# One of the five payload products of a sorting turn made by GpSimd instead of VectorE

## The chip, the cores and the metric

The kernel runs on one core of one Trainium2 chip. The metric is the device time of one execution in microseconds (us). Before the change, three executions took 6367.40, 6364.41 and 6361.51 us; the median is 6364.41 us. One more execution was recorded by the hardware profiler and took 6368.02 us.

## The reference

Two graph layers run on 12500 nodes with 32 features and 400000 edges that are sorted by destination. The first is a weighted Laplacian, the second a relational layer with attention. Before each, the node rows are normalised and clipped at zero.

```python
# layer 0
diff = u[col] - u[row]
laplacian = segment_sum(weights[:, None] * diff, row, num_segments=N)
# layer 1
msg = einsum('eb,ebo->eo', w_comp[etype], einsum('ei,bio->ebo', h[src], weight))
a = tanh(relu(sum(x_hat * y_hat, -1) / sqrt(32)))       # x_hat, y_hat: linear in h[src], h[dst]
nei = segment_sum(a[:, None] * msg, dst, num_segments=N)
```

In layer 0 `row` is the source of an edge, so its sums go to nodes in an order that the edges do not have. The kernel sorts the edges into buckets of source nodes for that layer.

## The kernel before, in words

The 400000 edges are 125 turns of 3200: 25 columns (TS) of 128 partitions. The kernel has four parts. A preparation loads and casts the edge lists. The sorting stage (the subject here) takes one turn after another and puts each edge of a turn into one of 36 buckets of nodes and, in its bucket, into one of 128 slots. The bucket stage goes through the 36 buckets and sums layer 0. The message stage goes through the 125 turns again and computes layer 1; its source rows are gathered by GpSimd (`gather_turn`, line 827), 25 indirect DMAs a turn.

There are no tile pools: every wait is written by hand. Each engine has its own program, and it executes its instructions in the order in which they stand. A semaphore is a counter that `then_inc` raises when an instruction is complete, and `wait_ge` holds the engine until it has reached a value. The programs of a turn in the sorting stage are these.

- ScalarE, `list_turn` (line 989): `base_copy` and `cum_copy` take counts of the next turn out of PSUM; `pair_lists` (line 982) writes `list_now` of the turn after that, which holds the bucket number and five payload values of each edge, each twice side by side; `dst_copy` and `slot_copies` (lines 978, 979) take the results out.
- TensorE, `list_turn` (line 1255): `count_buckets` (line 1225) and `rank_edges` (lines 1235, 1237) for the next turn, then `turn_dst`, and `fill_slots` (line 1251) for this turn: 25 matmuls of `slot_hot` by `pay_hot`, 180 columns wide, which move the five payloads into their slots.
- VectorE, `list_turn` (line 1627), for turn i: `picks` (line 1629), the one-hot of the buckets of turn i + 1 (`bucket_hots`, line 1615), the reduction of `picks` to ranks (line 1635), a wait for the fill of turn i - 1, payload product 0 of turn i + 1 (line 1623), the rank written twice (line 1640), the one-hot of the slots `slot_hot` (line 1642), and payload products 1 to 4 of turn i + 1 (line 1623). A payload product multiplies `bucket_hot` by one payload value of each edge: 128 partitions by 900 bf16 elements, two inputs in SBUF, output in SBUF.
- SyncE, `list_moves`: one load and one store a turn.
- GpSimd has nothing to do in this stage. Its program writes some constants, waits for stores of the preparation (lines 775 to 779: `s_h0d`, `s_wst`, `s_tails`, `s_tst`), among them a store of zeros into `window_sums` (line 587, semaphore `s_wst`), and then waits for `s_flag`, which comes when the sorting stage is over.

`bucket_hot`, `list_now` and `pay_hot` have two buffers, one for even and one for odd turns; `slot_hot` has one. The turns run in a hardware loop of pairs, with the last turn written out behind it.

Of the kernel before, what the change touches and what calls it, by code (L numbers as in the profile page):

```python
# [5 lines left out]
ALU = mybir.AluOpType  # L6
# [7 lines left out]
P = 128  # L14
TS = 25
# [5 lines left out]
ONE = 1  # L21
# [61 lines left out]
def gnn_kernel(nc, x, src, dst, edge_type_86, edge_weight, L1_gnn_weight, L1_gnn_w_comp,  # L83
# [5 lines left out]
    S = E // SE  # L89
# [14 lines left out]
    PAIRS = (S - 2) // 2  # L104
# [6 lines left out]
    NBP = NB + NB % 2  # L111
    PAYS = 5
# [37 lines left out]
    with ExitStack() as ctx:  # L150
# [3 lines left out]
        def sem(name):  # L154
            return ctx.enter_context(nc.semaphore(name))
# [147 lines left out]
        def in_lists(name, shape, dt=F32):  # L303
            return list_time.enter_context(nc.sbuf_tensor(name, shape, dt))

        pay_cols = in_lists("pay_cols", [P, LISTED, TS, S], BF16)
        list_now = in_lists("list_now", [P, 2, LISTED, TS, 2], BF16)
        slot_no = in_lists("slot_no", [P, SLOTS], BF16)
        earlier = in_lists("earlier", [P, P], BF16)
        later_chunks = in_lists("later_chunks", [P, 2 * TS - 1], BF16)  # L310
        lists16 = sq_space[:].bitcast(BF16)[:, 0:4 * TS * NBP].rearrange("p (c t b) -> p c t b", c=4, b=NBP)
        bucket_hot, cum_sb, picks = lists16[:, 0:2], lists16[:, 2], lists16[:, 3]
# [8 lines left out]
        pay_hot = hot_space[:, 0:2 * TS * PAYS * NBP].rearrange("p (c t j b) -> p c t j b", c=2, j=PAYS, b=NBP)  # L321
# [111 lines left out]
        s_hot = sem("bucket_hots_ready")  # L433
# [3 lines left out]
        s_cumc = sem("bucket_ranks_copied")  # L437
        s_listed = sem("edge_lists_paired")
        s_payhot = sem("payload_hots_ready")
        s_picked = sem("bucket_ranks_picked")  # L440
        s_ranked = sem("slot_ranks_ready")
        s_slot = sem("slot_hots_ready")
        s_permuted = sem("slots_filled")
# [23 lines left out]
        s_gate = sem("pool_gate")  # L467
# [286 lines left out]
        def _(pool):  # L754
# [72 lines left out]
            def gather_turn(i):  # L827
# [4 lines left out]
                for p, (a, e) in enumerate(GROUPS):  # L832
                    for t in range(a, e):
                        nc.gpsimd.indirect_dma_start(  # L834
                            rows_x[:, i.b, t, 0:F], None, h1_dram,
                            bass.IndirectOffsetOnAxis(ap=idx[:, i.b, t:t + 1], axis=0)).then_inc(s_gotx[i.b][p], 16)

            pool.wait_ge(s_flag, 1)
            unfit = pool.value_load(flag[0:1, 0:1], min_val=0, max_val=4 * P)
            with pool.If(unfit != 0):  # L840
# [45 lines left out]
        def _(act):  # L886
# [95 lines left out]
            def pair_lists(i):  # L982

                act.wait_ge(s_payhot, i + 1)
                act.sem_inc(s_agate, 1)
                nc.scalar.copy(list_now[:, i.b, :, :, :].rearrange("p j t c -> p (j t) c"),
                               pay_cols[:, :, :, i.ds()].rearrange("p j t s -> p (j t s)").unsqueeze(2).broadcast_to([P, LISTED * TS, 2])).then_inc(s_listed, 1)

            def list_turn(i, after, later):
                if after is not None:  # L990
                    base_copy(after)
                    cum_copy(after)
                if later is not None:
                    pair_lists(later)
                dst_copy(i)
                slot_copies(i)
# [49 lines left out]

            act.wait_ge(s_lists, 4)
            pair_lists(Turn(0))
            pair_lists(Turn(1))
            base_copy(Turn(0))  # L1050
            cum_copy(Turn(0))
# [99 lines left out]
        def _(pe):  # L1151
# [94 lines left out]
            def fill_slots(i):  # L1246

                pe.wait_ge(s_payhot, i + (1 + 2))
                pe.wait_ge(s_slot, i + (1 + ONE))
                for t in range(TS):  # L1250
                    ins = nc.tensor.matmul(pay_ps[:, 0:PAYS * NBP], slot_hot[:, t, :], pay_hot[:, i.b, t, :, :].rearrange("p j b -> p (j b)"),  # L1251
                                           start=t == 0, stop=t == TS - 1)
                ins.then_inc(s_permuted, 1)

            def list_turn(i, after):
                if after is not None:
                    count_buckets(after)
                    rank_edges(after)
                turn_dst(i)
                fill_slots(i)  # L1260
# [196 lines left out]
            with pe.Else():  # L1457
# [7 lines left out]
                for q in range(7):  # L1465
                    k = 5 if q < 6 else 2
# [20 lines left out]
        def _(dve):  # L1487
# [121 lines left out]
            dve.wait_ge(s_split, 4)  # L1609
            steps.done(nc.vector.memset(cum_sb, 0.0))  # L1610

            def bucket_hots(i):

                dve.wait_ge(s_listed, i + 1)
                nc.vector.tensor_tensor(bucket_hot[:, i.b, :, :].rearrange("p t (b c) -> p t b c", c=2),
                                        list_now[:, i.b, PAYS, :, :].unsqueeze(2).broadcast_to([P, TS, NBP // 2, 2]),
                                        bucket_no[:].rearrange("p (b c) -> p b c", c=2).unsqueeze(1).broadcast_to([P, TS, NBP // 2, 2]),
                                        ALU.is_equal).then_inc(s_hot, 1)

            def payload_hot(i, j):  # L1620
                if j == 0:
                    dve.wait_ge(s_hot, i + 1)
                return nc.vector.tensor_tensor(pay_hot[:, i.b, :, j, :].rearrange("p t (b c) -> p t b c", c=2),  # L1623
                                               bucket_hot[:, i.b, :, :].rearrange("p t (b c) -> p t b c", c=2),
                                               list_now[:, i.b, j, :, :].unsqueeze(2).broadcast_to([P, TS, NBP // 2, 2]), ALU.mult)

            def list_turn(i, after):
                dve.wait_ge(s_cumc, i + (1 + ONE))
                nc.vector.tensor_tensor(picks, bucket_hot[:, i.b, :, :], cum_sb, ALU.mult).then_inc(s_picked, 1)  # L1629
                if after is not None:  # L1630
                    bucket_hots(after)
                dve.wait_ge(s_picked, i + (1 + ONE))
                rank = ranks_of[:, i.ds(), :].rearrange("p s t -> p (s t)")
                with nc.allow_low_precision(reason="one rank and zeros"):
                    nc.vector.tensor_reduce(rank, picks, AX_X, ALU.add).then_inc(s_ranked, 1)  # L1635
                dve.wait_ge(s_permuted, i + ONE)
                if after is not None:
                    payload_hot(after, 0)
                dve.wait_ge(s_ranked, i * 2 + 1)
                nc.vector.tensor_scalar(rank_now[:], rank.unsqueeze(2).broadcast_to([P, TS, 2]), 0.0, None, ALU.max).then_inc(s_ranked, 1)  # L1640
                dve.wait_ge(s_ranked, i * 2 + 2)
                nc.vector.tensor_tensor(slot_hot.rearrange("p t (q c) -> p t q c", c=2),  # L1642
                                        slot_no[:].rearrange("p (q c) -> p q c", c=2).unsqueeze(1).broadcast_to([P, TS, SLOTS // 2, 2]),
                                        rank_now[:].unsqueeze(2).broadcast_to([P, TS, SLOTS // 2, 2]), ALU.is_equal).then_inc(s_slot, 1)
                if after is not None:
                    for j in range(1, PAYS - 1):
                        payload_hot(after, j)
                    payload_hot(after, PAYS - 1).then_inc(s_payhot, 1)

            dve.sem_inc(s_lists, 1)  # L1650
            bucket_hots(Turn(0))
            for j in range(PAYS - 1):
                payload_hot(Turn(0), j)
            payload_hot(Turn(0), PAYS - 1).then_inc(s_payhot, 1)
            with dve.Fori(0, PAIRS) as k:
                for b in range(2):
                    list_turn(Turn(k, b), Turn(k, b + 1))
            for i in range(2 * PAIRS, S):
                list_turn(Turn(i), Turn(i + 1) if i + 1 < S else None)
# [301 lines left out]
            with dve.Else():  # L1961
# [11 lines left out]
                for q in range(7):  # L1973
                    k = 5 if q < 6 else 2
# [68 lines left out]
```

## Time and profile before

| | |
|---|---|
| median of three executions | 6364.41 us |
| profiled execution | 6368.02 us |
| its span | 6366.0 us |
| VectorE busy | 4358.6 us (68%) |
| TensorE matmul busy | 4262.4 us (67%) |
| TensorE weight load busy | 3146.1 us (49%) |
| GpSimd busy | 2987.7 us (47%) |
| ScalarE busy | 1532.1 us (24%) |

The span is the time from the first to the last instruction of the record; the execution's own time is 2.0 us more. The span in 40 equal slices of 159 us each, with each digit the busy share of a slice in tenths and PEclk the clock granted to TensorE in tenths of its full speed:

```
PE   4777767888888866666666666666666666666665
DVE  7999999999999985555555555555555555555554
ACT  3333326666666640000000000000000000000000
POOL 0000000000000007777777777777777777777775
PEclk8889889999999986666666666666666666666666
```

The sorting stage lies in slices 1 to 6 (up to about 940 us), the bucket stage in slices 6 to 15, and the message stage behind it. In the rows, PE is TensorE's matmul, PEld its weight load, DVE is VectorE, ACT ScalarE, POOL GpSimd, SPq the queue of SyncE. `hot_space` holds both `pay_hot` and `slot_hot`, and `sq_space` holds `bucket_hot`, `cum_sb` and `picks`. L1623 is line 1623.

### The profile page before, as it was taken

To read this page: it belongs to the slowest core of one execution; us is meant where nothing else is said; L and a number is where in the kernel's file an instruction comes from. 1 tells how busy PE (TensorE), PEld (TensorE's weight loads), DVE (VectorE), ACT (ScalarE), POOL (GpSimd) and SP (SyncE) were. 2 spreads that over 40 slices of the span, in tenths; PEclk is the share of its full clock that TensorE was granted. 3 is DMA by queue.
4 is the path that set the end of the run, shared out by engine and by line. 5 is a ranking of instruction groups with operands and counts; after the bars stand their busy time and mean duration, and the time that the engine had idled before them with its cause. 6 is when DMAs were issued, how large, how long until landed. Compare 5 with 4: busy or idle time off the path is not lost.

```text
span 6366.0 us, 157320 instructions
## 1 busy us (share of the span) xinstructions
PE 4262.4 (67%) x60498; PEld 3146.1 (49%) x60498; DVE 4358.6 (68%) x6046; ACT 1532.1 (24%) x6647; POOL 2987.7 (47%) x3143
## 2 busy tenths in 40 slices
PE   4777767888888866666666666666666666666665
PEld 3666656666666644444444444444444444444443
DVE  7999999999999985555555555555555555555554
ACT  3333326666666640000000000000000000000000
POOL 0000000000000007777777777777777777777775
PEclk8889889999999986666666666666666666666666
DMA  4000002233332321000000000000000000000001
GB/s 99 5 5 5 5 26 102 108 108 108 109 108 108 108 90 29 14 14 14 14 14 14 15 14 14 14 14 14 14 14 14 14 14 14 14 14 14 15 14 32
DMA packets 217937, 236.96 MB, mean 37 GB/s; under 512 B 138170, under 2 KB 188219, under 8 KB 216369
## 3 DMA queue, kind: packets, MB, share of 16 engines
q1 hardware_dynamic: 117891, 184.96, 9.0%
q0 software_dynamic: 100000, 51.40, 5.5%
q8 instruction: 27, 0.44, 0.0%
q14 instruction: 19, 0.16, 0.0%
HBM read 218.16 MB, written 17.95 MB: 37 GB/s over the span
## 4 chain that ended last, share of the span: by engine, by line
POOL 43%; issue 29%; DVE 24%; PE 2%; DMA 1%; DVEq 1%; SPq 0%; POOLq 0%; ACT 0%; ACTq 0%
POOL rows_x L834 43%; DVE node_hot L1760 8%; DVE hot_space L1623 5%; DVE value L1751 2%; DVE value L1744 2%; DVE at_slot L1737 2%; DVE sq_space L1744 1%; DVE sq_space L1629 1%; DVE sq_space L1751 1%; DVE rank_now L1640 0%; DMA selectors<-in_edge_type_dram 0%; PE bank L1375 0%; DVE ranks_of L1635 0%; DVE coef_at L1828 0%; PE bank L1311 0%
## 5 line engine op out<-in xcount | busy, mean ns | idle before, releaser
L834 POOL DMA_INDIRECT rows_x<-h,idx x3125 | 2982.3, 954 | 1000.4 <-issue 990.1
L1311 PE MATMUL bank<-key_rows,ident 125*128 125x512 bf16 x1750 | 918.1, 551 | 690.8 <-DVE at_dst L1784 580.3
L1806 DVE TENSOR_TENSOR pair<-rows_x,bank 128x330 f32<-128x330 f32 x375 | 165.2, 442 | 1764.4 <-PE bank L1325 932.3
L858 POOL MEMSET rows_x<- 128x50 f32 x1 | 0.2, 188 | 2337.6 <-DMA lap_rows<-lap_out 2337.6
L1760 DVE TENSOR_TENSOR node_hot<-node_no,node_now 128x2436 bf16<-128x2436 bf16 (+1 forms) x648 | 1017.4, 1573 | 0.0
L1311 PEld LDWEIGHTS bank<-key_rows,ident 125*128 (+1 forms) x1750 | 220.0, 131 | 1379.8 <-DVE at_dst L1784 929.2
L1338 PE MATMUL bank<-coef_at,rows_x 128*32 128x119 f32 x6250 | 368.5, 404 | 711.9 <-DVE coef_at L1828 711.9
L1338 PEld LDWEIGHTS bank<-coef_at,rows_x 128*32 128x32 f32 x6250 | 317.3, 171 | 734.4 <-issue 731.6
L1069 ACT COPY z_sb<-bank 128x476 f32<-128x476 f32 x250 | 134.7, 539 | 2035.4 <-PE bank L1338 2035.0
L1284 PE MATMUL bank<-node_hot,value 128*99 128x348 bf16 x2988 | 521.7, 315 | 152.9 <-DVE node_hot L1760 152.9
L1784 DVE TENSOR_SCALAR at_type<-bank,part 86x512 bf16<-86x512 f32 x875 | 559.3, 684 | 83.1 <-PE bank L1311 61.1
L1020 ACT ACTIVATE value<-bank,value 128x32 f32<-128x32 f32 x2988 | 549.0, 355 | 151.9 <-PE bank L1271 151.5
L1784 DVE TENSOR_SCALAR at_dst<-bank,part 128x512 bf16<-128x512 f32 x875 | 560.0, 688 | 19.6 <-PE bank L1311 8.2
L1323 PE MATMUL bank<-rel_parts,at_type 86*128 86x49 bf16 x9375 | 536.6, 192 | 1.7 <-DMA u_window<-u_parts 1.7
L1325 PE MATMUL bank<-u_window,at_dst 128*128 128x33 bf16 x9375 | 529.6, 182 | 0.0
L1323 PEld LDWEIGHTS bank<-rel_parts,at_type 86*128 86x128 bf16 x9375 | 481.0, 100 | 44.8 <-issue 44.8
L1325 PEld LDWEIGHTS bank<-u_window,at_dst 128*128 128x128 bf16 x9375 | 495.8, 101 | 0.0
L1350 PE MATMUL bank<-wblock,z_sb 128*49 128x128 f32 x4250 | 491.4, 274 | 0.7 <-ACT z_sb L1069 0.7
L1284 PEld LDWEIGHTS bank<-node_hot,value 128*99 128x99 bf16 x2988 | 345.0, 126 | 286.0 <-DVE node_hot L1760 235.5
L1350 PEld LDWEIGHTS bank<-wblock,z_sb 128*49 128x49 f32 x4250 | 459.5, 124 | 5.4 <-issue 1.1
L1828 DVE TENSOR_TENSOR coef_at<-coef,bank 128x2975 f32<-128x2975 f32 x125 | 406.7, 3254 | 15.6
L1251 PE MATMUL bank<-hot_space 128*128 128x180 bf16 x3125 | 341.1, 279 | 104.3 <-DVE hot_space L1642 103.7
(199 smaller groups left out, 5655.6 us busy)
## 6 DMA issues: line engine op xcount, KB each, us to landing
at_slot<-slot_rows SPq DMA_DIRECT2D x180, 672.0 KB, 3.9
rows_x<-h,idx POOLq DMA_INDIRECT x3125, 2.4
at_slot<-slot_rows SPq DMA_DIRECT2D x36, 640.0 KB, 3.8
h<-hn SPq DMA_DIRECT2D x2, 1568.0 KB, 7.0
u_window<-u_parts SPq DMA_DIRECT2D x125, 24.8 KB, 1.7
windows<-h_parts SPq DMA_DIRECT2D x125, 24.0 KB, 1.7
u_parts<-u_parts_sb SPq DMA_DIRECT2D x1, 2425.5 KB, 7.7
h_parts<-windows SPq DMA_DIRECT2D x1, 2352.0 KB, 7.4
```

Of the source, the lines that this page charges most:

```text
L834: nc.gpsimd.indirect_dma_start(rows_x[:, i.b, t, 0:F], None, h1_dram, bass.IndirectOffsetOnAxis(ap=idx[:, i.b, t:t + 1], axis=0)).then_inc ...
L1020: ins = nc.scalar.mul(v[:, j, 0, 0:F], pick_ps[q % 2][j // 16][:, j % 16 * F:(j % 16 + 1) * F], v[:, j, 0, F:M1])
L1251: ins = nc.tensor.matmul(pay_ps[:, 0:PAYS * NBP], slot_hot[:, t, :], pay_hot[:, i.b, t, :, :].rearrange("p j b -> p (j b)"), start=t == 0, ...
L1284: ins = nc.tensor.matmul(lap_ps[0:PARTS, 0:BN], value_high[q % 3][:, j, :, 1], node_hot[:, r, j - r * RUN, :], start=a + j == 0, stop=a + ...
L1311: nc.tensor.matmul(spread_ps[n % 2][0:rows, 0:e - a], ident16[0:S, i.ds()].broadcast_to([S, rows]), key_rows[0:S, q, a:e], start=True, sto ...
L1323: nc.tensor.matmul(uv_ps[p][:, o:o + MS], types_t, rel_parts[:, q, :], start=q == 0, stop=False)
L1325: ins = nc.tensor.matmul(uv_ps[p][:, o:o + M1], keys, u_window[:, i.b, q * M1:(q + 1) * M1], start=False, stop=q == 2)
L1338: ins = nc.tensor.matmul(z_ps[c // 4][j * F:(j + 1) * F, (c % 4) * ZC:(c % 4 + 1) * ZC], rows_x[:, i.b, t, 0:F], coef_at[:, t, :, :].rearr ...
L1350: ins = nc.tensor.matmul(r_ps[0:KD * KD, 0:P], z_sb[:, b, :, :].rearrange("p c d -> p (c d)"), wblock[:, b, :], start=b == 0, stop=b == KB ...
L1760: nc.vector.tensor_tensor(node_hot[:, r, 0:n, :].rearrange("p s (m c) -> p s m c", c=2), node_no[:].rearrange("p (m c) -> p m c", c=2).uns ...
L1784: nc.vector.tensor_scalar(to[:, i.b, a:e], spread_ps[n % 2][0:rows, 0:e - a], part[0:rows, 0:1], None, ALU.is_equal).then_inc(s_compared, 1)
L1828: nc.vector.tensor_tensor(coef_at[:], coef[:].unsqueeze(3).broadcast_to([P, TS, KB, KD]), rank_hot.unsqueeze(2).broadcast_to([P, TS, KB, K ...
```

## The change

Payload product 4 of every turn (`PAYS - 1`) leaves VectorE's program and is made by a new function in GpSimd's program, `last_payload_hot`, with the same operands and the same output. It is called for all 125 turns, ahead of the wait for `s_flag` and behind the waits of lines 775 to 779. It waits until the bucket one-hot of its turn is ready (`s_hot`) and until the fill of two turns before is complete (`s_permuted`), since that fill reads the buffer of `pay_hot` that it writes.

A new semaphore, `s_payhot2`, counts these products. Three places wait for it. `fill_slots` on TensorE waits for the product of its own turn. `pair_lists` on ScalarE waits until the product that read its `list_now` buffer is complete. `bucket_hots` on VectorE, which writes turn i + 1, waits for the product of turn i - 1, which read the same buffer of `bucket_hot`. The other products, their places and their order stay.

```diff
+            def last_payload_hot(i):
+                pool.wait_ge(s_hot, i + 1)
+                pool.sem_inc(s_gate, 1)
+                if i.whole is not None or i.n:
+                    pool.wait_ge(s_permuted, i + (ONE - 1))
+                    pool.sem_inc(s_gate, 1)
+                nc.gpsimd.tensor_tensor(pay_hot[:, i.b, :, PAYS - 1, :].rearrange("p t (b c) -> p t b c", c=2),
+                                        bucket_hot[:, i.b, :, :].rearrange("p t (b c) -> p t b c", c=2),
+                                        list_now[:, i.b, PAYS - 1, :, :].unsqueeze(2).broadcast_to([P, TS, NBP // 2, 2]),
+                                        ALU.mult).then_inc(s_payhot2, 1)
+            pool.sem_inc(s_payhot2, 2)
+            last_payload_hot(Turn(0))
+            with pool.Fori(0, PAIRS) as k:
+                for b in range(2):
+                    last_payload_hot(Turn(k, b + 1))
+            for i in range(2 * PAIRS + 1, S):
+                last_payload_hot(Turn(i))
             pool.wait_ge(s_flag, 1)
...
             def pair_lists(i):
                 act.wait_ge(s_payhot, i + 1)
+                act.wait_ge(s_payhot2, i + 1)
...
             def fill_slots(i):
                 pe.wait_ge(s_payhot, i + (1 + 2))
+                pe.wait_ge(s_payhot2, i + (1 + 2))
...
-            def bucket_hots(i):
+            def bucket_hots(i, earlier):
+                if earlier is not None:
+                    dve.wait_ge(s_payhot2, earlier + 2)
                 dve.wait_ge(s_listed, i + 1)
...
                 if after is not None:
-                    bucket_hots(after)
+                    bucket_hots(after, i)
...
                 if after is not None:
-                    for j in range(1, PAYS - 1):
+                    for j in range(1, PAYS - 2):
                         payload_hot(after, j)
-                    payload_hot(after, PAYS - 1).then_inc(s_payhot, 1)
+                    payload_hot(after, PAYS - 2).then_inc(s_payhot, 1)
...
-            bucket_hots(Turn(0))
-            for j in range(PAYS - 1):
+            bucket_hots(Turn(0), None)
+            for j in range(PAYS - 2):
                 payload_hot(Turn(0), j)
-            payload_hot(Turn(0), PAYS - 1).then_inc(s_payhot, 1)
+            payload_hot(Turn(0), PAYS - 2).then_inc(s_payhot, 1)
```

## Rows read from the trace of the kernel before

**Rows 1.** Busy time by stretch: us, then PE, PEld, DVE, ACT, POOL, clock, DMA, GB/s.

```profile
102.50:924.60 822.10, 596.90 (x9531) 512.88 (x9529) 817.91 (x1222) 250.55 (x856) 0.00 (x0) 0.86 0.04 6
```

**Rows 2.** Timeline of VectorE over one turn: start, us, what, count, idle before.

```profile
599.81 2.23 DVE L1623 TENSOR_TENSOR hot_space<-sq_space,list_now 128x900 bf16<-128x900 bf16 x4
601.96 0.62 DVE L1629 TENSOR_TENSOR sq_space<-sq_space 128x900 bf16<-128x900 bf16 x1
602.50 0.62 DVE L1615 TENSOR_TENSOR sq_space<-list_now,bucket_no 128x900 bf16<-128x900 bf16 x1
603.03 1.08 DVE L1635 TENSOR_REDUCE ranks_of<-sq_space 128x900 bf16 x1
604.03 0.62 DVE L1623 TENSOR_TENSOR hot_space<-sq_space,list_now 128x900 bf16<-128x900 bf16 x1
604.57 0.20 DVE L1640 TENSOR_SCALAR rank_now<-ranks_of 128x50 bf16 x1
604.80 1.83 DVE L1642 TENSOR_TENSOR hot_space<-slot_no,rank_now 128x3200 bf16<-128x3200 bf16 x1
606.54 2.23 DVE L1623 TENSOR_TENSOR hot_space<-sq_space,list_now 128x900 bf16<-128x900 bf16 x4
```

**Rows 3.** Timeline of TensorE and ScalarE in the same turn.

```profile
603.17 0.80 PE L1225 MATMUL bank<-sq_space,later_chunks 128*25 128x36 bf16 x25 [1.01 <-DVE sq_space L1615]
605.65 0.97 ACT L963 CAST sq_space<-bank 128x504 bf16<-128x504 f32 x2 [1.37 <-PE bank L1237]
606.77 2.12 PE L1251 MATMUL bank<-hot_space 128*128 128x180 bf16 x25 [1.10 <-DVE hot_space L1642]
```

**Rows 4.** Timeline of two turns with a slower fill, and of the last.

```profile
613.50 3.91 PE L1251 MATMUL bank<-hot_space 128*128 128x180 bf16 x25 [0.82 <-DVE hot_space L1642]
617.50 0.62 DVE L1623 TENSOR_TENSOR hot_space<-sq_space,list_now 128x900 bf16<-128x900 bf16 x1
...
929.98 3.91 PE L1251 MATMUL bank<-hot_space 128*128 128x180 bf16 x25 [1.10 <-DVE hot_space L1642]
933.93 0.20 DVE L1640 TENSOR_SCALAR rank_now<-ranks_of 128x50 bf16<-128x50 bf16 x1 [0.28 <-PE bank L1251]
```

**Rows 5.** Groups of POOL instructions: busy us, mean ns of one, idle before.

```profile
L859 POOL MEMSET wblock<- 128x2176 f32 x1 | 1.9, 1931 | 0.0
L755 POOL MEMSET xn<- 32x1408 f32 x1 | 1.3, 1266 | 0.3 <-POOLq L2033 0.3
L770 POOL TENSOR_SCALAR_AFFINE_SELECT ident<-ident 128x128 f32<-128x128 f32 x1 | 0.3, 292 | 0.2 <-POOL eno L767 0.2
L759 POOL MEMSET ident<- 128x128 f32 x1 | 0.2, 204 | 0.1
```

**Rows 6.** Timeline of POOL and VectorE at the start of the message stage.

```profile
2398.86 0.95 POOL L834 DMA_INDIRECT rows_x<-h,idx  x1 [0.30 <-issue]
...
2415.09 2.35 POOL L834 DMA_INDIRECT rows_x<-h,idx  x1 [0.30 <-issue]
2415.48 1.85 DVE L1947 CAST u_parts_sb<-u_wide 128x3234 bf16<-128x3234 f32 x1
2417.37 3.53 DVE L1948 TENSOR_TENSOR u_wide<-u_wide,u_parts_sb 128x3234 f32<-128x3234 f32 x1
2417.75 5.14 POOL L834 DMA_INDIRECT rows_x<-h,idx  x1 [0.30 <-issue]
2420.93 1.85 DVE L1949 CAST u_parts_sb<-u_wide 128x3234 bf16<-128x3234 f32 x1
2422.81 3.53 DVE L1950 TENSOR_TENSOR u_parts_sb<-u_wide,u_parts_sb 128x3234 bf16<-128x3234 f32 x1
2423.20 3.96 POOL L834 DMA_INDIRECT rows_x<-h,idx  x1 [0.30 <-issue]
```

**Rows 7.** Timeline at the start of the sorting stage.

```profile
91.26 0.67 SPq L587 DMA_DIRECT2D window_sums<-zero_tile  x1
101.75 2.75 PE L1251 MATMUL bank<-hot_space 128*128 128x180 bf16 x25 [0.40 <-DVE hot_space L1642]
104.21 0.62 DVE L1615 TENSOR_TENSOR sq_space<-list_now,bucket_no 128x900 bf16<-128x900 bf16 x1
```

**Rows 8.** Busy time by stretch at the start of the stage, columns as in rows 1.

```profile
104.00:106.00 2.00, 1.29 (x32) 0.97 (x29) 2.00 (x4) 0.57 (x3) 0.00 (x0) 1.00 1.65 173
106.00:108.00 2.00, 1.33 (x28) 0.98 (x28) 1.97 (x3) 0.64 (x2) 0.00 (x0) 1.00 0.76 85
108.00:110.00 2.00, 1.51 (x20) 1.54 (x21) 2.00 (x5) 0.85 (x3) 0.00 (x0) 1.00 0.08 15
```

More of the change, by code:

```diff
@@ L439, in gnn_kernel @@
         s_payhot = sem("payload_hots_ready")
+        s_payhot2 = sem("last_payload_hots_ready")
         s_picked = sem("bucket_ranks_picked")
```

## The prediction, made before the changed kernel ran

> **What bounds the kernel now.** I read the page first: five engines, none busy all the time, so the stages have to be read apart. The view of busy time by stretch gives for the sorting stage VectorE busy 817.91 of 822.10 us, TensorE 596.90, ScalarE 250.55 and GpSimd nothing [rows 1]. The reader is to see that one engine sets this stage and one is free. The timeline of VectorE then gives the turn: its four products start at 599.81 and those of the next turn at 606.54, so a turn is 6.73 us, and 125 of them are 841 us [rows 2]. Starts are what counts here: the rows are 0.62 us long but follow each other at 602.50 - 601.96 = 0.54 us, since each begins before the end of the one ahead. A product removed is worth 0.54 us, not 0.62.
>
> Whatever the sorting stage gains or loses reaches the end in full. The later stages start from the flag that its last turn releases, and nothing of them runs earlier.
>
> **Removed.** One product a turn from VectorE: -0.54 us in 124 turns, -67 us, if nothing else comes to bound the turn. Two things could. The first is the loop through the other engines: counting starts at 603.17, when the bucket one-hot is ready, and the ranks that the next `picks` needs are copied by 605.65 + 0.97 = 606.62 [rows 3]. From `picks` at 601.96 to there are 4.66 us, far below a turn of 6.73 - 0.54 = 6.19 us, so this stays hidden. The second is the fill. Product 0 of the next turn waits for it. At full clock it ends at 606.77 + 2.12 = 608.89, two microseconds before it is needed [rows 3]. At TensorE's lower level it takes 3.91 us: from 613.50 to 617.41, and product 0 starts at 617.50 [rows 4]. That is 0.09 us of slack, and the last turn shows the wait itself, 0.28 us, once products are missing ahead of it [rows 4]. In such a turn a shorter VectorE program would gain some 0.05 us. The granted clock of the stretch is 0.86 [rows 1]; between the levels 1.0 and 0.5 that is 0.28 of the time at the lower one. So with GpSimd at no cost the gain would be 124 x (0.72 x 0.54 + 0.28 x 0.05) = 50 us.
>
> **Added: the product on GpSimd.** The trace has no two-input operation of this engine. I build its time from its other operations [rows 5]. Writing costs (1931 - 1266) / (2176 - 1408) = 0.866 ns an element, and 47 ns are left over as fixed. With one input 128 elements take 292 ns where writing alone takes 204: 0.69 ns an element for reading one input. Two inputs: 47 + 900 x (0.866 + 2 x 0.69) = 2070 ns; I take 2.1 us. The lower bound is 0.83 us, as if only written; the upper is 4.0 us, each input at the whole pace of the one-input row (292 / 128 = 2.28 ns, twice, by 900). As a matter of throughput all of these fit in a turn. As latency they fit too: `fill_slots` of a turn comes a whole turn after its bucket one-hot, so the three new waits find the product done.
>
> The Trainium skill, "GPSIMD Engine Reference", section "Elementwise — side-by-side cycle accounting", has a two-input addition of 2048 float32 elements at 4497 ns on this engine. As an estimate from that page, 900 elements would be 1.98 us; the sum below would come out 15 us lower.
>
> **Where it collides.** The decisive question is whether both engines can work from SBUF at once. The timeline at the start of the message stage answers a part of it. An indirect DMA normally takes GpSimd 0.95 us [rows 6]. The one issued at 2417.75, just behind the start of VectorE's product of two SBUF tensors (2417.37, 3.53 us), took 5.14 us: over the rest of that product and over the cast behind it, to 2422.89, 0.11 us after the cast. The next, at 2423.20, took 3.96 us and ended 0.82 us after the product beside it [rows 6]. So GpSimd is held while VectorE reads two SBUF inputs. VectorE, first in both cases, was not lengthened. What the row can't show is VectorE coming second against an operation that reads.
>
> I take it that it works both ways: who has begun finishes. In our turn GpSimd is released by the bucket one-hot, complete at 602.50 + 0.62 = 603.12. VectorE then starts the reduction, which has one input, at 603.03, and needs its second input again at 604.03 for product 0 [rows 2]. TensorE reacts to the same release in 0.05 us [rows 3]; for GpSimd, with two waits and two increments, I take 0.30 us: start 603.42, end 605.52. Product 0 is then held from 604.03 to 605.52, 1.49 us. Net: +1.49 - 0.54 = +0.95 us a turn, a turn of 7.68 us, +118 us over 124. In such a long turn the slow fills have over a microsecond of slack, so the clock plays no part.
>
> Bounds of this step. If only order mattered and GpSimd could use every free moment, VectorE's two-input work, 6.19 less 1.00 of reduction and 0.23 of the short rank operation = 4.96 us, and GpSimd's 2.1 us would still exclude each other: 7.06 us, +0.33 a turn, +41 us. If GpSimd started only at 604.03 ahead of product 0: 2.1 - 0.54 = +1.56, +193 us. No collision: -50 us. Between these I take +118, since the release at 603.12 is a row and the one-input reduction behind it leaves the way free. For the product's own bounds the same sum gives (603.42 + 0.83 - 604.03) - 0.54 = -0.32 a turn, -40 us, and (3.39 - 0.54) = +2.85 a turn, +353 us.
>
> The Trainium skill, "SBUF — State Buffer", section "Who interferes with whom", says that a VectorE instruction with two SBUF inputs and a GpSimd instruction that reads SBUF contend, and that the one that starts second is blocked until the first is complete. The trace agrees for GpSimd as the second [rows 6]. The rule speaks against this change; by it alone the sum is the +118 us above, and a reader who drops it has the same sum from the rows.
>
> **Added: the start.** GpSimd's products stand behind its waits for the preparation, one of them for the zeros stored to `window_sums`, issued at 91.26 [rows 7]. The DMA rate is 173 GB/s up to 106, 85 from 106 to 108 and 15 after it [rows 8], so that store lands at about 107.5. Product 0 of GpSimd then ends at 109.6. `bucket_hots` of turn 2, which ran at 104.21, waits for it, and the fill that ran at 101.75 too [rows 7]: 5.4 us late, and about 6 with the fill behind it. Once, in every case. Bounds: 4 us (short product) and 10 us (long one, and turn 1's product colliding).
>
> **Sum.** +118 + 6 = +124 us against the profiled execution, span 6366.0 and 2.0 around it, 6368.0. The median of the runs is 3.6 us below that; I put the sum on the median: 6364 + 124 = 6488 us.
>
> **Rivals.**
>
> *A: no collision that counts.* VectorE comes second and isn't held, as the rows never show it lengthened [rows 6]. Then -50 + 6 = -44: 6320 us. For it: the rows show only GpSimd held. Against it: the same resource has to serve both, and a gain survives only if VectorE loses less than 0.54 us to an operation of 2.1 us, a quarter of it. Chance 0.15.
>
> *B: a small collision.* GpSimd yields and works in VectorE's gaps (+41 + 6 = 6411 us), or its product is short; at about 1.15 us the held time is 0.54 us and nothing changes. For it: the cast at 2420.93 got in ahead of the waiting DMA [rows 6]. Against it: GpSimd asks in the middle of a reduction, when nobody holds anything. Chance 0.12, of which 0.02 faster, 0.06 the same, 0.04 slower.
>
> *C: a long product or a late start.* With 16-bit elements and three nested counts the product may take 3 to 4 us; every microsecond above 2.1 adds 124 us. At 4.0 us: 6364 + 353 + 6 = 6723 us. A late start gives 6364 + 193 + 6 = 6563 us. Beyond a turn's length, the wait in `bucket_hots` would set the turn. Chance 0.15.
>
> My forecast, slower through VectorE being held for the rest of GpSimd's product, has 0.58. Its own range is 6420 to 6600 us. The range for 8 in 10 has to reach case A: 6315 to 6610 us; most of C is left out. What a measurement of this kernel can tell from no change is about 0.2%, 13 us. Faster: 0.15 + 0.02 = 0.17. Same: 0.06. Slower: 0.58 + 0.04 + 0.15 = 0.77.
>
> **What would show it.** In the timeline of VectorE, product 0 starts about 1.5 us after the end of the reduction, or its row is that much longer, and all other rows keep their pace; three products follow `slot_hot`; the turn is 7.7 us. If the turn is 6.2 us at full clock and 6.7 beside slow fills, case A holds. GpSimd's row should be some 2.1 us and start about 0.3 us behind the bucket one-hot; a row of 3 us or more is case C, one spread over VectorE's gaps case B. At the start, the first product at about 107.5 us shows the wait for the zeros. The granted clock should be above 0.86. I am wrong if the turn is below 6.73 us, or if GpSimd's product is beside VectorE's two-input rows and neither is longer.

## The result, and the profile after

The changed kernel takes 6473.88 us (median of 4 executions, 6472.74 to 6477.63) against 6362.96 us before (4 executions, 6359.35 to 6367.40). The ratio is 1.0175, with a 95% interval from 1.0157 to 1.0193: 111 us slower, where +124 us to 6488 us was forecast. The profiled execution has a span of 6471.4 us.

Busy time by stretch, columns as in [rows 1], for the sorting stage of the changed kernel:

```profile
115.00:1040.00 925.00, 651.09 (x9609) 562.09 (x9606) 904.83 (x1109) 251.80 (x862) 235.46 (x124) 0.80 0.02 5
```

VectorE is still busy nearly all the time, although it has one product less in each turn, and the granted clock of TensorE fell from 0.86 to 0.80. The timeline of VectorE, POOL and the fill over two turns shows why a busy VectorE says little here:

```profile
602.90 1.08 DVE L1659 TENSOR_REDUCE ranks_of<-sq_space 128x900 bf16 x1
603.25 1.70 POOL L846 TENSOR_TENSOR hot_space<-sq_space,list_now 128x900 bf16<-128x900 bf16 x1 [4.64 <-DVE sq_space L1639]
603.90 1.54 DVE L1647 TENSOR_TENSOR hot_space<-sq_space,list_now 128x900 bf16<-128x900 bf16 x1
605.59 1.83 DVE L1666 TENSOR_TENSOR hot_space<-slot_no,rank_now 128x3200 bf16<-128x3200 bf16 x1
607.33 1.70 DVE L1647 TENSOR_TENSOR hot_space<-sq_space,list_now 128x900 bf16<-128x900 bf16 x3
607.56 3.25 PE L1273 MATMUL bank<-hot_space 128*128 128x180 bf16 x25 [2.02 <-DVE hot_space L1666]
...
609.48 0.62 DVE L1639 TENSOR_TENSOR sq_space<-list_now,bucket_no 128x900 bf16<-128x900 bf16 x1
610.02 1.08 DVE L1659 TENSOR_REDUCE ranks_of<-sq_space 128x900 bf16 x1
610.99 2.18 POOL L846 TENSOR_TENSOR hot_space<-sq_space,list_now 128x900 bf16<-128x900 bf16 x1 [6.04 <-PE bank L1273]
611.02 0.62 DVE L1647 TENSOR_TENSOR hot_space<-sq_space,list_now 128x900 bf16<-128x900 bf16 x1
611.78 3.08 DVE L1666 TENSOR_TENSOR hot_space<-slot_no,rank_now 128x3200 bf16<-128x3200 bf16 x1
614.78 1.69 DVE L1647 TENSOR_TENSOR hot_space<-sq_space,list_now 128x900 bf16<-128x900 bf16 x3
```

The first turn is the forecast's. GpSimd's product starts at 603.25, 0.27 us behind the bucket one-hot, in the middle of the one-input reduction. It ends at 604.95. Product 0 of VectorE begins at 603.90 and is 1.54 us long instead of 0.62 [rows 2]: a hold of 0.92 us, which shows as busy time in VectorE's row. The turn (603.90 to 611.02) is 7.12 us.

The second turn was not forecast. The releaser of POOL is the fill here. A slower fill ended only at 610.81, later than the bucket one-hot (610.10), so GpSimd and product 0 started together. Product 0 kept its 0.62 us, and GpSimd's row stretched to 2.18 us: GpSimd was the second here, though its row begins 0.03 us earlier. The next VectorE operation with two inputs, `slot_hot`, is 3.08 us instead of 1.83 [rows 2]: 1.25 us held.

The view of waits counts both kinds of turn (engine line, what it waited for, us in total, times, longest):

```profile
POOL hot_space L846 <- PE bank L1273: 493.8, 81, 6.7
POOL hot_space L846 <- DVE sq_space L1639: 304.4, 44, 105.2
DVE hot_space L1647 <- PE bank L1273: 16.0, 50, 0.4
```

So 81 of 125 products were released by a fill. In 71 of these turns `slot_hot` was held for 1.25 us. In the other 10 GpSimd came just ahead of product 0, which was held for 1.15 to 1.46 us; in 43 turns with a release by the one-hot it was held for 0.91 to 0.99 us. The longer rows come to 142 us in all, and the last line shows 16.0 us more, in which VectorE itself waited for a slow fill ahead of product 0.

From the first `slot_hot` to the last the stage went from 834.4 us (99.78 to 934.17) to 930.2 us (117.00 to 1047.24): a mean turn of 7.50 us against 6.73, +95.9 us. The other term is the start; the timeline of ScalarE, VectorE and POOL there:

```profile
107.82 0.83 ACT L1007 COPY list_now<-pay_cols 128x300 bf16<-128x300 bf16 x2 [23.55 <-POOLq L851]
108.32 0.63 DVE L1639 TENSOR_TENSOR sq_space<-list_now,bucket_no 128x900 bf16<-128x900 bf16 x1 [17.00 <-ACT list_now L1007]
109.13 2.04 POOL L846 TENSOR_TENSOR hot_space<-sq_space,list_now 128x900 bf16<-128x900 bf16 x1 [105.19 <-DVE sq_space L1639]
```

And ScalarE's first copy in the kernel before:

```profile
91.60 0.83 ACT L986 COPY list_now<-pay_cols 128x300 bf16<-128x300 bf16 x2 [7.23 <-DVEq L1650]
```

In the changed kernel this copy waited for POOL's queue, 16.2 us longer. The first `slot_hot` came 17.2 us late. Together that is +113.1 us, and the first gather of the message stage came 112.9 us later (2495.41 against 2382.49). The spans differ by 105.4 us; these two profiled executions differ by 7.5 us in the message stage, which the change doesn't touch and for which I tested no cause.

### The profile page after: what moved, and what is told of

The parts are those of the page before. It is cut to its first block, busy times and chain, and to the rows that moved or that the text cites. A ratio compares the mean times of both kernels' runs of the same rounds, so it can differ in the third digit from the quotient of the medians.

```text
span 6471.4 us, 158001 instructions
## 1 busy us (share of the span) xinstructions
PE 4310.2 (67%) x60498; PEld 3190.3 (49%) x60498; DVE 4440.0 (69%) x5921; ACT 1528.1 (24%) x6647; POOL 3220.7 (50%) x3268
## 4 chain that ended last, share of the span: by engine, by line
POOL 41%; issue 26%; DVE 23%; PE 7%; DMA 1%; ACT 1%; DVEq 1%; SPq 0%; POOLq 0%; ACTq 0%
POOL rows_x L835 41%; DVE node_hot L1784 8%; PE bank L1273 3%; DVE hot_space L1666 2%; DVE hot_space L1647 2%; DVE value L1775 2%; DVE value L1768 2%; DVE at_slot L1761 2%; DVE sq_space L1775 1%; DVE sq_space L1768 1%; DVE sq_space L1653 1%; PE bank L1246 1%; PE bank L1333 0%; PE bank L1258 0%; DVE coef_at L1852 0%
## 5 line engine op out<-in xcount | busy, mean ns | idle before, releaser
L1784 DVE TENSOR_TENSOR node_hot<-node_no,node_now 128x2436 bf16<-128x2436 bf16 (+1 forms) x648 | 913.0, 1410 | 0.0
L846 POOL TENSOR_TENSOR hot_space<-sq_space,list_now 128x900 bf16<-128x900 bf16 x125 | 238.3, 1906 | 798.2 <-PE bank L1273 493.8
L1273 PE MATMUL bank<-hot_space 128*128 128x180 bf16 x3125 | 387.0, 303 | 211.2 <-DVE hot_space L1666 211.2
L1273 PEld LDWEIGHTS bank<-hot_space 128*128 128x128 bf16 x3125 | 354.3, 124 | 225.7 <-issue 224.9
```

What stands on the lines that cost most here:

```text
L846: nc.gpsimd.tensor_tensor(pay_hot[:, i.b, :, PAYS - 1, :].rearrange("p t (b c) -> p t b c", c=2), bucket_hot[:, i.b, :, :].rearrange("p t ...
L1784: nc.vector.tensor_tensor(node_hot[:, r, 0:n, :].rearrange("p s (m c) -> p s m c", c=2), node_no[:].rearrange("p (m c) -> p m c", c=2).uns ...
```

## The experiments

Theory 1 is the forecast's: VectorE's operations with two SBUF inputs and GpSimd's product exclude each other. The rivals were the added waits, and TensorE's slow fills. Each kernel was compared with the kernel before on the same chip; "before" in this section is that median. Turns are means between the starts of `slot_hot`, 124 in number.

**GpSimd's product left out, all waits kept.**

```diff
-                nc.gpsimd.tensor_tensor(pay_hot[:, i.b, :, PAYS - 1, :]..., ALU.mult).then_inc(s_payhot2, 1)
+                pool.sem_inc(s_payhot2, 1)
...
-            pool.sem_inc(s_payhot2, 2)
+            for b in range(2):
+                nc.gpsimd.memset(pay_hot[:, b, :, PAYS - 1, :], 0.0).then_inc(s_payhot2, 1)
+            pool.wait_ge(s_payhot2, 2)
```

> Nobody makes payload product 4: its slice of pay_hot is set to zero once, and GpSimd only raises the semaphore of each turn, behind the same waits as in the changed kernel. All waits, the late start and VectorE's shorter program stay; only GpSimd's work on SBUF is gone. Theory 1 (VectorE's two-input operations and GpSimd's product exclude each other): the hold of 0.9 to 1.25 us a turn goes, the turn falls to 6.19 us at full clock and about 6.7 us beside slow fills; before -50 us +17 us of late start, 6330 us. Rival 2 (the added waits and the longer chain between the engines are the cost): the time stays near 6474 us, above 6440 us. Rival 3 (the slow fills set the turn, since TensorE's clock is lower): little gain against the kernel before, 6363 to 6400 us.

Measured: 6324.48 us, before 6368.73, ratio 0.9931 (0.9914 to 0.9947). The mean turn is 6.23 us, although the start is as late as in the changed kernel (first `slot_hot` at 116.13). This prices both halves of the change: VectorE's shorter program is worth 0.50 us a turn, 62 us, and GpSimd's work costs 7.50 - 6.23 = 1.27 us a turn, 157 us. The added waits cost nothing inside the turn, so rival 2 falls. Rival 3 falls as the cause of the loss, but slow fills have a part in it. Of the 157 us, 142 stand in the longer VectorE rows of the changed kernel, and about 14 in VectorE's own waits for a fill, which are 16.0 us there and 2.4 us here:

```profile
DVE hot_space L1646 <- PE bank L1272: 2.4, 8, 0.4
```

**GpSimd writes the same slice without reading.**

```diff
-                nc.gpsimd.tensor_tensor(pay_hot[:, i.b, :, PAYS - 1, :]..., ALU.mult).then_inc(s_payhot2, 1)
+                nc.gpsimd.memset(pay_hot[:, i.b, :, PAYS - 1, :], 0.0).then_inc(s_payhot2, 1)
```

> GpSimd sets the slice of product 4 to zero in every turn (writes 128x900 bf16, reads nothing) instead of multiplying; all waits stay. If only GpSimd's reads exclude VectorE's two-input operations (theory 1 in its narrow form), the time is that of the kernel in which GpSimd does nothing, within 10 us, and no VectorE row is longer than in the kernel before. If writes exclude them too, about 0.9 us of GpSimd from 0.27 us behind the bucket one-hot reaches 0.2 us into product 0, and 0.3 us or more in the turns that wait for a slow fill: 25 to 40 us above that kernel. Rival 2 (waits): near 6474 us.

Measured: 6324.24 us, before 6368.73. Timeline of VectorE in one turn, then of POOL:

```profile
606.42 1.08 DVE L1656 TENSOR_REDUCE ranks_of<-sq_space 128x900 bf16 x1
607.42 0.62 DVE L1644 TENSOR_TENSOR hot_space<-sq_space,list_now 128x900 bf16<-128x900 bf16 x1
```

```profile
606.75 0.85 POOL L846 MEMSET hot_space<- 128x900 bf16 x1 [5.29 <-DVE sq_space L1636]
```

The write runs to 607.60, 0.18 us into product 0, and neither row is longer. In 30 turns, released by a fill, the write starts beside product 0, and no VectorE row of the stage is longer there either. GpSimd's writes don't hold VectorE.

**GpSimd reads one input.**

```diff
-                nc.gpsimd.tensor_tensor(pay_hot[:, i.b, :, PAYS - 1, :]..., ALU.mult).then_inc(s_payhot2, 1)
+                nc.gpsimd.tensor_copy(pay_hot[:, i.b, :, PAYS - 1, :], bucket_hot[:, i.b, :, :]).then_inc(s_payhot2, 1)
```

> GpSimd copies the bucket one-hot into the slice of product 4 (one input from SBUF) instead of multiplying; the values of product 4 are left out. If one input is enough to exclude VectorE's two-input operations, VectorE is held by the part of the copy behind the reduction: at 1.2 to 1.7 us a copy, 0.5 to 1.0 us a turn, 6400 to 6460 us. If only two-input operations of GpSimd hold it, the time is that with a memset, 6324 us.

Measured: 6379.65 us, before 6370.27, ratio 1.0015 (1.0005 to 1.0025); a turn of 6.70 us. It is 55 us above the memset, outside the range of either reading. The rows settle which reading holds. Timeline of VectorE, then of POOL:

```profile
504.21 0.81 DVE L1644 TENSOR_TENSOR hot_space<-sq_space,list_now 128x900 bf16<-128x900 bf16 x1
...
511.37 2.32 DVE L1663 TENSOR_TENSOR hot_space<-slot_no,rank_now 128x3200 bf16<-128x3200 bf16 x1
```

```profile
503.61 0.94 POOL L846 COPY hot_space<-sq_space 128x900 bf16<-128x900 bf16 x1 [4.69 <-DVE sq_space L1636]
510.69 1.33 POOL L846 COPY hot_space<-sq_space 128x900 bf16<-128x900 bf16 x1 [6.14 <-PE bank L1270]
```

One input is enough: product 0 is held 0.19 us here (58 turns), and `slot_hot` 0.49 us where a fill released the copy (66 turns). I had the copy at 1.2 to 1.7 us; it takes 0.94.

**Both: five products on VectorE, a sixth on GpSimd.**

```diff
-                nc.gpsimd.tensor_tensor(pay_hot[:, i.b, :, PAYS - 1, :]...
+                pool.wait_ge(s_payhot2, i + 2)
+                nc.gpsimd.tensor_tensor(spare_hot[:, :, :]...
...
-                    for j in range(1, PAYS - 2):
+                    for j in range(1, PAYS - 1):
                         payload_hot(after, j)
-                    payload_hot(after, PAYS - 2).then_inc(s_payhot, 1)
+                    payload_hot(after, PAYS - 1).then_inc(s_payhot, 1)
```

> VectorE makes all five products as before, and GpSimd makes a sixth, the same product as in the changed kernel, into a scratch tile that nobody reads, behind the same waits. Theory 1: VectorE is held as in the changed kernel and gets nothing for it: the kernel before +17 us of late start + 124 holds of 0.92 to 1.25 us, 6495 to 6535 us; slot_hot or product 0 is that much longer in each turn. Rival 2 (the shorter VectorE program runs into waits): no hold here, 6380 us. A hold that TensorE's slow fills hide in part would give 6440 to 6495 us.

Measured: 6536.38 us, before 6368.73, ratio 1.0263 (1.0246 to 1.0280). The turn is 7.94 us, 1.22 more than before, just above the expectation's upper end. VectorE's longer rows account for all of it: 42 of `slot_hot` by 1.25 us, and 82 of product 0 by 1.20 us in the mean. In 41 of the 82 a fill released GpSimd shortly ahead of product 0, and the hold is 1.2 to 1.4 us, which the expectation didn't have.

**The same without the wait for the fill**, which a scratch tile doesn't need:

```diff
-                if i.whole is not None or i.n:
-                    pool.wait_ge(s_permuted, i + (ONE - 1))
-                    pool.sem_inc(s_gate, 1)
```

> The kernel with the sixth product on scratch, without GpSimd's wait for the fill, so that each product is released by the bucket one-hot. Its holds should all be of product 0: 0.9 to 1.0 us, a turn of 7.73 us throughout, with no slot_hot row above 1.83 us: 6369 + 17 + 124 x 1.0 = 6510 us, against 6536 us. If the release does not matter, the time stays at 6536 us.

Measured: 6494.24 us, before 6370.27. Nearly all turns are 7.6 us; product 0 is 1.43 to 1.51 us in all 124, and `slot_hot` 1.8 us in all 125. That is 16 us below what was expected, as the hold is 0.88 us in the mean. The release by the fill is therefore real and costs 42 us in this pair.

**A second reduction ahead of product 0.**

```diff
                     nc.vector.tensor_reduce(rank, picks, AX_X, ALU.add).then_inc(s_ranked, 1)
+                    if i.whole is not None or i.n:
+                        dve.wait_ge(s_ranked, i * 3)
+                    nc.vector.tensor_reduce(spare_ranks[:], picks, AX_X, ALU.add).then_inc(s_ranked, 1)
...
```

The later waits for `s_ranked` count three instead of two a turn.

> The changed kernel with a second reduction of picks on VectorE behind the first (into a scratch tile), so that its one-input stretch ahead of product 0 is 1.0 us longer. Theory 1: GpSimd's product, released by the bucket one-hot, then ends before product 0 starts, and product 0 is back at 0.62 us; a full-clock turn is 6.19 + 1.0 = 7.2 us instead of 7.12 us, and a slow fill has ended before product 0 too, so the turns of 7.8 to 8.4 us go. The stage's mean turn is 7.2 us against 7.50 us: although work is added, the kernel is up to 37 us faster than the changed one, 6437 to 6450 us. Rival (the hold is a fixed cost of a GpSimd instruction in the turn, wherever it lies): 124 us more, 6598 us.

Measured: 6497.00 us, before 6370.27: missed by some 50 us. Timeline of VectorE in two turns, then of POOL:

```profile
505.33 1.46 DVE L1648 TENSOR_TENSOR hot_space<-sq_space,list_now 128x900 bf16<-128x900 bf16 x1
...
512.37 1.08 DVE L1663 TENSOR_REDUCE spare_ranks<-sq_space 128x25 bf16<-128x900 bf16 x1
513.37 0.61 DVE L1648 TENSOR_TENSOR hot_space<-sq_space,list_now 128x900 bf16<-128x900 bf16 x1
```

```profile
504.60 1.71 POOL L847 TENSOR_TENSOR hot_space<-sq_space,list_now 128x900 bf16<-128x900 bf16 x1 [6.33 <-PE bank L1274]
511.79 1.69 POOL L847 TENSOR_TENSOR hot_space<-sq_space,list_now 128x900 bf16<-128x900 bf16 x1 [5.48 <-DVE sq_space L1640]
```

Where the bucket one-hot released GpSimd (45 turns), product 0 is unheld at 0.61 us, as theory 1 says, and `slot_hot` is never held. But 80 releases still came from a fill, most of them in the second reduction; in 74 of these turns product 0 is held, by 0.73 us in the mean, and the mean turn is 7.62 us. I had again taken the slow fills to be out of the way. The fixed-cost rival is refuted by the row at 513.37.

**The start mended**: GpSimd's products and the first increment of `s_payhot2` stand ahead of its waits for the preparation.

```diff
+            pool.sem_inc(s_payhot2, 2)
+            last_payload_hot(Turn(0))
+            ...
             pool.wait_ge(s_h0d, 16)
             pool.wait_ge(s_wst, FIRST)
```

> The changed kernel with GpSimd's products and their first increment ahead of its waits for the preparation's stores. The first ScalarE copy of the stage came at 107.8 us instead of 91.6 us, which I put down to that increment. Expected: the stage starts at about 92 us as in the kernel before, and the time is 16 us less than the changed kernel, 6458 us; the turns stay at 7.5 us. If the start is hidden elsewhere, the time stays at 6474 us.

Measured: 6466.05 us, before 6368.73, ratio 1.0152. The first `slot_hot` is at 100.60, 16.4 us sooner, with the same mean turn of 7.50 us. By the times the gain is 110.9 - 97.3 = 13.6 us; 16 were expected.

**Eight of 25 columns on GpSimd**, with the early start (`PART = 8`; VectorE's product 4 begins at column 8).

> Early start; GpSimd makes only 8 of the 25 columns of product 4, VectorE the other 17. GpSimd's part should be 0.15 + 8/25 of 1.5 us, 0.65 us, and end with the reduction, so product 0 is not held in full-clock turns; VectorE's product 4 falls by 8/25 of 0.47 us, 0.15 us. In turns with a slow fill it starts beside product 0 and holds slot_hot by some 0.3 us. Theory 1: 18 us less for full-clock turns, given back where fills are slow: 6345 to 6385 us. If GpSimd's time does not shrink with its elements, it is near 6440 us.

Measured: 6367.96 us, before 6370.27, ratio 0.9996 (0.9987 to 1.0006): no difference, inside what was expected. Full-clock turns are 6.6 us; 29 `slot_hot` rows are held, at 2.1 us, and 20 rows of product 0, at 0.85 to 1.08 us. All 49 belong to releases by a fill.

**The product moved beside the reduction.** GpSimd makes the product of turn i once `picks` of turn i is done. Buffer and inputs are then long free, so the wait for the fill goes.

```diff
-                pool.wait_ge(s_hot, i + 1)
-                pool.sem_inc(s_gate, 1)
-                if i.whole is not None or i.n:
-                    pool.wait_ge(s_permuted, i + (ONE - 1))
-                    pool.sem_inc(s_gate, 1)
+                pool.wait_ge(s_picked, i + (1 + ONE))
+                pool.sem_inc(s_gate, 1)
```

> The whole product 4 on GpSimd, started early, and moved: GpSimd makes the product of turn i when picks of turn i is done, a turn later than in the changed kernel. It needs no wait for a fill, and it asks while VectorE is in the next bucket one-hot, so it should begin as that one ends, with the reduction. Theory 1: product 0 is held for about 1.5 - 0.9 = 0.6 us in every turn and slot_hot never; a turn of 6.8 us, 6370 + 10 = 6380 us; TensorE's clock back to 0.85 or more. If the hold is set by the product's whole length whatever it starts beside, 7.1 us a turn, 6415 us. If only the count of operations mattered, 6466 us as with the early start alone.

Measured: 6363.87 us, before 6368.84, ratio 0.9991 (0.9982 to 1.0001). That is 102 us below the early start alone, for the same operation on the same engine, and 16 us below what was expected. All turns but the first are 6.7 us. The edit changes two things at once, the release and the place: without the wait for the fill alone, product 0 was held 0.88 us in the free sixth product above, and here it is 0.42 us in the mean. Timeline of VectorE, then of POOL:

```profile
505.44 0.62 DVE L1636 TENSOR_TENSOR sq_space<-list_now,bucket_no 128x900 bf16<-128x900 bf16 x1
505.98 1.08 DVE L1656 TENSOR_REDUCE ranks_of<-sq_space 128x900 bf16 x1
506.98 1.11 DVE L1644 TENSOR_TENSOR hot_space<-sq_space,list_now 128x900 bf16<-128x900 bf16 x1
```

```profile
505.71 1.90 POOL L780 TENSOR_TENSOR hot_space<-sq_space,list_now 128x900 bf16<-128x900 bf16 x1 [4.79 <-DVE sq_space L1650]
```

GpSimd asks at 505.71, inside the one-hot, and its row is 0.20 us longer than alone: it waits, and works beside the reduction. Product 0 is held 0.49 us here.

**Moved, and 14 columns**:

> As before it, but GpSimd makes 14 of the 25 columns and VectorE the other 11. GpSimd needs about 0.15 + 14 x 0.06 = 1.0 us, of which 0.9 lie beside the reduction; VectorE's product 4 falls by 14 x 0.019 = 0.26 us. Theory 1: turns of 6.45 to 6.55 us where the fill is fast, 6.6 to 6.7 where it is slow: 15 to 30 us below the kernel before, 6340 to 6355 us. Rival (each GpSimd instruction costs VectorE a fixed hold): 6370 us or above.

Measured: 6339.98 us, before 6368.84, ratio 0.9954 (0.9940 to 0.9967); no VectorE row is longer than before, and 112 turns are 6.5 us.

**Moved, and 11 columns**:

> GpSimd makes 11 of 25 columns, 0.81 us, which end with the reduction: no VectorE row longer than in the kernel before. VectorE saves 11 x 0.019 = 0.21 us: turns of 6.5 us, 12 to 25 us below the kernel before, 6345 to 6358 us. Against 14 columns it tells whether the last three are worth more than they hold.

Measured: 6345.38 us, before 6368.84, ratio 0.9964 (0.9950 to 0.9977), as expected. It is 5.4 us above 14 columns, and the executions of the two (6344.19 to 6347.68 and 6337.87 to 6341.15) don't overlap: the last three columns are worth more than they cost.

**Moved, and 17 columns**:

> The same with 17 columns on GpSimd. The hold of product 0 was 0.50 us with 25 columns, and GpSimd's product costs (1.69 - 0.67) / (25 - 8) = 0.060 us a column between the rows of 25 and of 8 columns, so the hold should just vanish at 25 - 0.50 / 0.060 = 16.7 columns. Theory 1: no VectorE row is longer, turns of 6.41 us at full clock against 6.47 with 14 columns, some 3 to 7 us less, 6333 to 6338 us, if slow fills do not give it back. If the hold starts earlier, product 0 is above 0.62 us and the time is that of 14 columns, 6340 us, or above.

Measured: 6339.62 us, before 6373.27, ratio 0.9946 (0.9932 to 0.9959). The time is just above the expected range, on a chip on which the kernel before is 4 us slower than in the other runs; the ratio is what the range had. The rows of product 0 are 0.63 to 0.65 us against 0.61 to 0.63 with 14 columns, so the hold just begins. Timeline of VectorE, then of POOL:

```profile
507.79 0.63 DVE L1646 TENSOR_TENSOR hot_space<-sq_space,list_now 128x900 bf16<-128x900 bf16 x1
```

```profile
506.51 1.42 POOL L781 TENSOR_TENSOR hot_space<-sq_space,list_now 128x612 bf16<-128x612 bf16 x1 [5.01 <-DVE sq_space L1652]
```

This version beats both kernels, 34 us below the kernel before. Against 14 columns the intervals overlap, so which of the two is better stays open.

## Why the prediction came out, point by point

- *What bounds the stage, and what a removed product is worth.* Right: 0.54 us a turn at full clock, 50 us in all forecast without a collision; 0.50 us a turn and 62 us with GpSimd's work left out. I kept the granted clock of before, and it rose to 0.92 in that kernel; with it the same formula gives 57 us. For the rest, 20 turns are above 6.2 us, but only 4 of them 6.7 us, at which I had priced every slow one.
- *The collision.* Right in kind: product 0 starts on time and is held for the rest of GpSimd's product. The term was mis-sized. GpSimd's product is 1.70 us when nobody is ahead of it, not 2.1, so the hold is 0.92 us and not 1.49, and such a turn is 7.12 us, not 7.68. (The upper bound of the product, 4.0 us, comes to 4.1 from its own rows; nothing came near it.)
- *"The slow fills have over a microsecond of slack, so the clock plays no part."* Wrong, and the step that failed. A hold of product 0 makes the turn longer ahead of `slot_hot`, and the fill starts behind it, so the hold gives the fill no slack. What a fill has is the stretch up to the next product 0, which shrank from 617.50 - 613.50 = 4.00 us [rows 4] to 611.02 - 607.56 = 3.46 us, and a fill at the lower clock level takes up to 3.91 us. I also looked only at whether product 0 would wait for the fill, and not at the new wait in GpSimd's own program. A slow fill ends behind the bucket one-hot and releases GpSimd late, and the hold lands on `slot_hot`: 1.25 us, in 71 turns of 125. I had listed the late start as rival C for a whole run, at +193 us, where it is a part of most turns.
- *The two errors nearly cancel*: 124 turns at +0.95 us were forecast, +118 us, and 124 at +0.77 us came, +95.9 us. With the product at its true size and every release by the one-hot, the forecast's sum is 124 x (7.12 - 6.73) = +48 us; the other half came from the slow fills. Together with a start that was 11 us too small, that the total came within 13 us is luck.
- *The clock.* Forecast above 0.86, measured 0.80. In the stretch from 130 to 860 us the granted clock was 0.92 with GpSimd's work left out (turn 6.23 us), 0.90 with 14 moved columns (6.49), 0.87 before (6.73), 0.82 with the free sixth product (7.60) and 0.80 here (7.50). The length of the turn alone doesn't set it: with the second reduction the clock was 0.84 at 7.62 us, with the copy 0.84 at 6.70 us, and with 25 moved columns 0.89 at 6.69 us. What sets it stays open. The changed kernel has more slow fills, 83 of 125 above 2.5 us against 47 before, and so more late releases. Whether late releases lower the clock in their turn isn't shown; no run set the clock by itself.
- *The start.* Forecast 6 us, measured 17.2. I followed the wait for the zeros to GpSimd's first product, but `pool.sem_inc(s_payhot2, 2)` stands behind the same waits, and ScalarE's first `pair_lists` needs it. The landing at about 107.5 us was right, as ScalarE's copy at 107.82 shows. The bound of 10 us was too low as well. The early start shows it: 16.4 of the 17.2 us go.
- *The rivals.* A falls: VectorE second is held, as the row of 1.54 us shows. B falls in this kernel; it describes the moved one with 25 columns, which came out at no change. C falls for the size of the product.

The Trainium skill, "SBUF — State Buffer", section "Who interferes with whom", says that a VectorE instruction with two SBUF inputs contends with a GpSimd instruction that reads SBUF and not with one that only writes. The runs agree in both halves: 6324.24 us with the write, 6324.48 us with nothing, and rows of 0.81 and 1.54 us against 0.62 beside one and two inputs. The estimate of 1.98 us for the product, worked out from the float32 figure in the Trainium skill, "GPSIMD Engine Reference", section "Elementwise — side-by-side cycle accounting", was nearer than my 2.1 us; the row has 1.70 us, and the measurement decides.

## What to carry to other kernels

Work moved from VectorE to GpSimd is paid for by what VectorE does beside it. Look for the stretch in which VectorE reads one input or none, release GpSimd so that it asks just before it, and move no more than fits: 17 columns beside a reduction of 1.08 us gained 34 us, the whole product beside two-input work lost 111. Of a new wait, ask when it opens in the slowest state of its releaser, and what stands ahead of a semaphore's first increment.

## What the runs showed of the hardware

The hold goes by order: an operation that has begun keeps its pace, and the second one's row contains its waiting. With GpSimd first, its product is 1.70 us and product 0 1.54 us; with product 0 first, they are 2.18 and 0.62 us. The rows' starts tell the order only down to a tenth of a microsecond: in the changed kernel GpSimd was still second where its row begins 0.01 to 0.03 us ahead of product 0 (11 turns), and first where it begins 0.10 us ahead or more.

The message stage of the kernel before holds a control for [rows 6], which the forecast didn't use:

```profile
3009.09 0.67 DVE L1815 TENSOR_TENSOR place<-iota_row,chunk_at 49x512 f32<-49x512 f32 x1
3009.43 1.16 POOL L834 DMA_INDIRECT rows_x<-h,idx  x1 [0.30 <-issue]
3010.91 3.25 DVE L1828 TENSOR_TENSOR coef_at<-coef,bank 128x2975 f32<-128x2975 f32 x1
3012.14 0.94 POOL L834 DMA_INDIRECT rows_x<-h,idx  x1 [0.30 <-issue]
```

All 120 indirect DMAs issued while `place` was made, from two inputs in SBUF, took 1.01 to 1.34 us. The 251 issued while `coef_at` was made, whose second input is in PSUM (`bank`), took 0.94 to 0.95 us, though that operation is five times as long.

GpSimd's two-input product on bf16 costs 1.02 us for 612 elements more (1.69 us for 900, 0.67 us for 288), 1.67 ns an element, where I had built 2.25 ns from its one-input rows. Its copy of 900 elements takes 0.94 us and its memset 0.85 us, so nearly all of the price of the first input that I had taken, 0.69 ns an element, is not there.
